# Shifted window attention on 8 cores: the A part of the output and the bias in 64 wide column tiles

### What is the reference?

```python
x = jnp.roll(x, (-SHIFT, -SHIFT), axis=(1, 2))          # x: group-normalised
xd = xw.reshape(b, nh, nw, DP, DR, DP, DR, c).max(axis=(4, 6))
q, k, v = xq @ Wq + bq, xd @ Wk + bk, xd @ Wv + bv      # split in 6 heads of 32
attn = jnp.einsum('hbwpc,hbwqc->hbwpq', q * scale, k)
attn = jnp.where(mask, -jnp.inf, attn + bias[:, None, None])
out = jnp.einsum('hbwpq,hbwqc->hbwpc', jax.nn.softmax(attn, axis=-1), v)
out = out.reshape(b, nh, nw, NQ, NHEAD * HD) @ Wo + bo
# layer: y = x + out of the group-normalised x
```

### What does the change do?

The A part of a window's output (128 channels) is computed as two products of 64 channels, on the lower and the upper column half, in alternation; the moving operand (probabilities) is the same for both. The bias product and the two mask products of the scores are split in the same two column halves; the mask of the last window column keeps its upper half alone, as its lower half is zero. The B part, the scores and everything on other engines are as before.

```diff
@@ -41,6 +41,9 @@
 KV = 3 * 128
 
 ZB = CB + 1
+
+
+COLUMN_HALVES = slice(0, CB), slice(CB, CA)
 
 
 QUARTERS = 128 // GROUPS
@@ -816,11 +819,14 @@
 
                 pe.wait_ge(a_kv, min(n + 2, STEPS))
                 o = of_scores()
-                mm(o, two_ident[:], bias16[:, None, :].to_broadcast([128, WH, HK]), start=True)
+                for half in COLUMN_HALVES:
+                    mm(o[half], two_ident[:, half], bias16[:, None, :].to_broadcast([128, WH, HK]), start=True)
                 if n >= STEPS - BLOCKS:
-                    mm(o, mask_left[:], masks16[:, 0:1].to_broadcast([128, WH, HK]))
+                    for half in COLUMN_HALVES:
+                        mm(o[half], mask_left[:, half], masks16[:, 0:1].to_broadcast([128, WH, HK]))
                 if n % BLOCKS == BLOCKS - 1:
-                    mm(o[:, WH - 1, :], mask_left_last[:], masks16[:, 1])
+                    half = COLUMN_HALVES[1]
+                    mm(o[half, WH - 1, :], mask_left_last[:, half], masks16[:, 1])
 
             def score(n):
                 k = n % ZS
@@ -861,15 +867,14 @@
                     elif n:
                         pe.wait_ge(v_y, n)
                 at_output = output_at(n)
-                for w in (range(WB) if part == 0 else (0, 4, 1, 5, 2, 6, 3, 7)):
+                if part == 0:
+                    turns = [(w, c, TB + NQ * w, COLUMN_HALVES[c]) for w in range(WB) for c in range(2)]
+                else:
+                    turns = [(w, w // WH, NQ * (w % WH), slice(CA, C)) for w in (0, 4, 1, 5, 2, 6, 3, 7)]
+                for w, c, column, cols in turns:
                     half, g = w // WH, w % WH
-                    if part == 0:
-                        o = acc(at_output + TB + NQ * w, NQ)
-                        first = w == 0
-                    else:
-                        o = acc(at_output + NQ * g, NQ, slice(CB * half, CB * half + CB))
-                        first = g == 0
-                    cols = slice(0, CA) if part == 0 else slice(CA, C)
+                    o = acc(at_output + column, NQ, COLUMN_HALVES[c])
+                    first = w == 0 if part == 0 else g == 0
                     for step, (s, t) in enumerate(((0, ph[k]), (0, pl[k]), (1, ph[k]))):
                         at = 128 * g + NQ * half
                         times = mm_loaded if step == 1 else mm
```

### What did one profiled run look like?

How to read it: one execution, slowest core, us unless ns; L and a number is a source line. 1 busy time by engine, 2 the same in 40 slices (tenths; PEclk the granted TensorE clock), 3 DMA queues, 4 the chain that set the end, 5 groups by cost and what they waited for, 6 DMA issues and landing times.

```text
span 581.2 us, 20894 instructions; the slowest of 8 cores (575.8 to 581.2 us)
## 1 busy us (share of the span) xinstructions
PE 414.3 (71%) x9046; PEld 343.9 (59%) x7830; DVE 457.9 (79%) x746; ACT 285.9 (49%) x580; POOL 310.3 (53%) x608
## 2 busy tenths in 40 slices
PE   0010000000588999999999999999999999999995
PEld 0000000000256888888888878888887888888874
DVE  2779978889866787887877878788775877888856
ACT  1000000000046767767767766767765677677662
POOL 7000000000048777777777777787786677777741
PEclk9999999999999999999999999999998999999998
DMA  8999999999926687999999987999999788879856
GB/s 253 340 350 346 345 309 347 342 340 338 319 70 151 186 234 198 234 205 240 226 232 241 207 218 181 251 221 227 236 212 245 176 229 211 241 214 224 202 159 191
DMA packets 82868, 140.79 MB, mean 242 GB/s; under 512 B 9682, under 2 KB 59220, under 8 KB 76884
## 3 DMA queue, kind: packets, MB, share of 16 engines
q1 hardware_dynamic: 81648, 138.45, 86.7%
q10 hardware_dynamic: 1124, 1.01, 0.7%
HBM read 76.50 MB, written 25.17 MB: 175 GB/s over the span
## 4 chain that ended last, share of the span: by engine, by line
PE 67%; DMA 16%; DVE 11%; issue 2%; ACT 1%; SPq 1%; POOL 1%; DVEq 0%; POOLq 0%; ACTq 0%
PE ps L724 56%; DMA stat_x<-stat_source 16%; DVE stats L523 8%; PE ps L733 6%; PE ps L847 5%; DVE stats L463 1%; SPq L256 1%; ACT folded_k L676 0%; DVE folded_v L554 0%; ACT folded_v L684 0%; SPq L260 0%; ACT kv L669 0%; ACT scores L690 0%; DVE wkv L432 0%; ACT k_b L644 0%
## 5 line engine op out<-in xcount | busy, mean ns | idle before, releaser
L676 ACT ACTIVATE folded_k<-ps 128x1024 f32<-128x1024 f32 (+1 forms) x128 | 96.8, 808 | 111.3 <-PE ps L724 111.2
L523 DVE BATCH_NORM_STATS2 stats<-stat_x 128x6 f32<-128x512 f32 x192 | 117.1, 676 | 28.4 <-DMA stat_x<-stat_source 28.4
L554 DVE TENSOR_TENSOR folded_v<-ps,folded_v 128x768 f16<-128x768 f32 (+1 forms) x128 | 91.0, 753 | 22.5 <-ACT folded_v L684 22.5
L724 PEld LDWEIGHTS ps<-ph,vw 96*128 96x128 f16 (+1 forms) x2048 | 77.4, 104 | 27.2 <-issue 26.1
L724 PE MATMUL ps<-ph,vw 96*128 96x64 f16 (+1 forms) x2048 | 91.7, 196 | 1.0 <-DVE pl L577 0.8
L724 PE MATMUL ps<-wkv 128*128 128x384 f16 x56 | 12.5, 387 | 109.4 <-DVE stats L523 109.4
L566 DVE TENSOR_REDUCE total<-scores 128x24 f32<-128x384 f32 x64 | 35.4, 553 | 59.6 <-ACT scores L690 59.5
L733 PE MATMUL ps<-pl,vw 96*128 96x64 f16 (+1 forms) x1024 | 82.2, 193 | 0.0
L376 POOL TENSOR_TENSOR rstd<-spread,power 128x2 f32<-128x2 f32 x1 | 0.7, 722 | 148.9 <-DVE spread L537 148.9
L644 ACT ACTIVATE kh_a<-pooled,shift,rstd 128x128 f16<-128x128 f32 x2 | 1.0, 492 | 158.3 <-DVE shift L542 158.2
L724 PE MATMUL ps<-kv,wq 32*128 32x128 f32 x1536 | 75.9, 288 | 2.1 <-DVE folded_v L554 1.3
(11 more groups left out here) (104 smaller groups left out, 962.5 us busy)
## 6 DMA issues: line engine op xcount, KB each, us to landing
stat_x<-stat_source SPq DMA_DIRECT2D x46, 1024.0 KB, 22.0
vw<-folded_v SPq DMA_DIRECT2D x384, 96.0 KB, 4.0
x_buf<-x SPq DMA_DIRECT2D x64, 384.0 KB, 5.6
y<-x_buf SPq DMA_DIRECT2D x63, 384.0 KB, 4.5
stat_x<-stat_source SPq DMA_DIRECT2D x8, 256.0 KB, 19.5
wkv<-Wkv ACTq DMA_DIRECT2D x1, 384.0 KB, 12.0
wq<-Wqt ACTq DMA_DIRECT2D x1, 256.0 KB, 16.0
y<-x_buf SPq DMA_DIRECT2D x1, 256.0 KB, 2.2
```

The costliest lines, as they stand in the source:

```text
L523: last = nc.vector.bn_stats(stats[span][:, at:at + 6], stat_x[k][:, BN * b:BN * b + BN])
L554: nc.vector.tensor_tensor(t[:, heads, 1], view, t[:, heads, 0], ALU.subtract).then_inc(v_fv, 1)
L676: last = nc.scalar.activation(to, given, ACT.Copy)
L724: return nc.tensor.matmul(o, left, right, start=start, stop=stop, skip_group_check=True)
```

### How long did it take before?

| what | value |
| --- | --- |
| time, median of 3 runs | 582.63 us (582.6 to 589.21) |
| the profiled execution's own time | 582.99 us |
| its span on the slowest core | 581.2 us (575.8 to 581.2 over the cores) |
| TensorE matmul busy | 414.3 us, 71%, 9046 instructions |
| TensorE weight load busy | 343.9 us, 59%, 7830 instructions |
| VectorE busy | 457.9 us, 79% |
| ScalarE busy | 285.9 us, 49% |
| GpSimd busy | 310.3 us, 53% |
| mean granted TensorE clock, slowest core | 0.994 |

### What did the forecast say?

The prediction took TensorE to bound the kernel after the statistics stage; per tile +0.07 + 0.01 - 0.10 = -0.02 us, up to -0.06, middle -0.04, times 64 is -2.6 us, giving 580 us, range 574 to 587 us.

### Faster or slower?

The kernel now needs 3.1% more time.

The kernel after the change takes 599.71 us (median of 4 runs, 598.4 to 602.5); the kernel before, beside it, 585.92 us (median of 4, 582.6 to 599.03). The ratio is 1.0306, 95% interval 1.0275 to 1.0338: slower by 3%. In some runs the cores of one die show a lower granted clock and the time is some per cent longer; such runs, here one of before at 599 us, count in the medians given but not in the ratios. The forecast of 580 us, 574 to 587 us, missed.

The account below looks back on a forecast made before the run.

Parts of the forecast that it names:

- TensorE bounds the tile stage: After the statistics stage TensorE is the limit: 67% of the chain that ended last, DMA 16%, VectorE (DVE) 11%.
- The A part in 48 matmuls of 64 columns runs at 16 ns each: A part of each tile: 48 matmuls, column halves side by side, take 0.78 us for 0.71 us, 0.07 us more.
- The bias stays at 0.16 us, plus 0.01 us: Bias of 384 columns in each tile: near 0.16 us if halves run side by side, plus 0.01 us for second issue.
- One change of tile form goes away, 0.10 us: Between bias and B part the tile form no longer changes, saving about 0.10 us; the change behind folded values stays.
- Together -0.04 us a tile: TensorE time per tile: sum -0.02 us, up to -0.06 without the slow start; middle -0.04, times 64 is -2.6 us.
- With matmuls back to back, so the change is worth 64 times what it does to one tile's TensorE time: Steady tile stage, one tile about 6.17 us: the kernel's time changes by 64 times one tile's change in TensorE time.
- The other side: A part: shared operand, doubled instructions allow only 22 ns per matmul; 1.06 us, +0.25 a tile, about 599; slower-by-over-2% chance 0.08.
- No other wait lies close enough; the clock stays up: Tile stage: no other engine's wait is close enough to swallow the gain of 2.6 us; clock stays at its upper level.

### Why was the prediction wrong?

The forecast was 580 us, against 582.6 us before; 599.7 us were measured. The main cause is that TensorE stood still for want of instructions: at the boundaries of its 256-instruction blocks it lost 16 to 25 us on each core (median 21.0), where the kernel before lost 1 to 6 us (median 2.1). Of 147 standstills over 0.4 us in the tile stage of the eight cores, 146 lie at one and the same count modulo 256, and end 1.3 to 1.9 us after a 16 KB packet of the instruction queue has landed. With most loads and stores of the tile stage left out, and TensorE's instructions as they were, the standstills fell to 1.5 to 2.5 us, and the changed kernel went from 599.7 to 578.5 us, while the kernel before, cut in the same way, went from 584.5 to 579.7 us.

- *TensorE bounds the tile stage.* Right. It was busy almost without a break before; in the changed kernel what bounds it in part is the supply of its instructions.
- *The A part in 48 matmuls of 64 columns runs at 16 ns each, 0.07 us more than the 0.71 us of before.* Right: 0.76 us, 0.05 us more. The two column halves run side by side even with a shared streamed operand.
- *The bias stays at 0.16 us, plus 0.01 us.* Right: 0.17 us to the next product.
- *One change of tile form goes away, 0.10 us.* Right in kind and nearly in size: from the bias to the B part 0.26 us became 0.17 us. The Trainium skill, "TensorEngine Tiling (Array Packing)", section "Key Properties", says that changing the tiling mode drains TensorE; the trace agrees, by that 0.09 us.
- *Together -0.04 us a tile.* Right in sign and somewhat low: 6.127 to 6.060 us, -0.067 us, some -4.3 us over 64 tiles. (The 6.17 us that it read for a tile include a mask product which most tiles don't have; the sum doesn't use it.)
- *"With matmuls back to back, so the change is worth 64 times what it does to one tile's TensorE time."* This is the step that failed: it put the supply of instructions at nothing. The tile has 309 instructions in place of 267 in a slightly shorter time, and the added ones lie in the densest place: the A part, the bias and the B part, 124 instructions in 1.32 us, where they had been 82 in 1.36. A block of 256 lasted 5.9 us in the median and 5.6 at the 5th percentile, and lasts 5.1 and 4.1 us now. The path of the next block takes its late start (median 1.3 us before, 2.0 after, up to 5 us) plus 1.4 us of transfer plus about 1.5 us until its first instruction runs; 5.9 us covered most of these sums, 5.1 us and above all 4.1 us do not.
- *The other side: issue or loading slows a matmul to 22 ns, about 599 us.* The time was hit by luck, the mechanism not: no matmul in a group became slower, and the loss is between instructions, in about 20 lumps a core of 0.3 to 2.4 us.
- *No other wait lies close enough; the clock stays up.* Wrong in its second half on some cores: some standstills of about 2 us were followed by stretches at 1.2 GHz (0.93 granted over 50 us of one core), others were not. It adds; on a core with 0.998 granted the span still grew by 21.0 us, from 575.8 to 596.8 us. There the standstills grew by 23.0 us (2.0 to 25.0), less the 4.3 us gained makes 18.7; of the remaining 2.3 us 1.1 lie in the run-out behind the last tile's output bias (16.1 for 15.0 us), and 1.2 us are not assigned.

What was to be seen before: the kernel before already had a few waits of "issue" of about 1 us in the tile stage, on its slowest core (180 to 580 us; us in all, times, longest), with no semaphore behind them:

```profile
PE ps L724 <- issue: 3.2, 5, 1.3
```

Their place in the count of instructions would have told what they were, and how little was left.

How the loss divides between shorter blocks and later transfers can be estimated from the traces. Take 1.45 us from landing to the first instruction, add it to each measured late start and transfer of one kernel, and set these sums against the measured block times of either kernel. The changed kernel's blocks with its own transfers give 24 us of standstill a core (20 measured in the mean), with the transfers of the kernel before 13 us; the blocks of the kernel before give 3 us with their own transfers (2.5 measured) and 6 us with those of the changed kernel. So the shorter blocks alone are about half of the loss. The later starts are in part its result: in the changed kernel a transfer started a median 2.5 us late in a block entered after a standstill and 1.6 us late in the others.

What stays open: that the number of instructions alone does it, at exactly the same tile time and traffic, was not shown by an edit. Two attempts to add 42 instructions a tile to the kernel before at no cost failed: products issued in pieces of 32 to 96 columns cost 0.46 us a tile (the tile took 6.59 us), and waits on semaphores met long before cost 96 ns for each wait instruction. With 32 of the changed kernel's instructions taken out again (277 in a tile, by leaving out one of the three products of the A part) its standstills fell to 9 to 19 us, less than expected, while the transfers started no earlier (a median 2.1 us late for 2.0). And how the start of a block's transfer comes to be late among the data transfers is inferred from its dependence on their amount; the queue itself wasn't looked into.

### What carries over to other kernels?

Where TensorE runs through an unrolled program of short matmuls without a break, its instruction stream has a budget of its own: divide the time of a stretch by its number of loads, matmuls and waits, and ask how long 256 of them last against the path of the next 256 (here about 3 us plus the time by which its transfer starts late, up to 5 us). A change that buys 0.07 us of array time with 42 instructions can lose more than it brings, so count instructions beside columns, above all in the densest part. In a profile, idle time with "issue" behind it in the middle of a group of like matmuls, always at one count modulo 256, is the sign. Here fewer data transfers relieved it most (median standstill of a core 21.0 to 1.9 us), 32 instructions fewer a tile only in part (to 15.4 us).

### What did the runs show of the hardware that was not expected?

- Waits on semaphores that were met long before cost TensorE 96 ns for each added wait instruction between folded products, at a mean granted clock of 0.86 (two conditions in each, and one more on the weight load behind them).
- A product of 128 columns issued as 32+32+64, the weights loaded once, took 80 ns for 56 ns.
- Instruction blocks of TensorE were fetched one ahead and no more: in the kernels before and after the change none of the transfers started over 0.35 us before TensorE had entered the block before it. From landing to the first instruction run passed at least 1.2 us in all kernels.
- The transfer of one 16 KB instruction block took 1.4 us in the median with the full data traffic and 1.5 us with little; what the traffic changed was when it started.
